# Causal attention from float32r operand pairs on 64-row halves of TensorE, in super-rows of 512 queries

### What is the reference?

```python
# b=2, s=4173, h=64, nh=4 heads, ne=4 experts, d=16
sx = jnp.einsum('bsh,ndh->bnsd', x, hl_w) + hl_b[None, :, None, :]
q = jnp.einsum('bnsd,neod->bneso', sx, wq)
k = jnp.einsum('bnsd,nod->bnso', sx, wk)
v = jnp.einsum('bnsd,nod->bnso', sx, wv)
causal = jnp.where(jnp.tril(jnp.ones((s, s), bool)), 0.0, -jnp.inf)
scores = jnp.einsum('bnesd,bntd->bnest', q, k) * d ** 0.5 + causal
att = jax.nn.softmax(scores, axis=-1)
qkv = jnp.einsum('bnest,bntd->bnesd', att, v)
# then a gate over the experts, layer norms, a small feed-forward part and a second gate
```

### Which lines change?

Queries and keys are split into two float32r parts instead of three bfloat16 ones, and three products of parts (48 rows) replace six; two more rows carry the maximum. The operands are held twice, on partitions 0 to 63 and 64 to 127, and matmuls alternate between the two halves of the array. The eight turns of the loop are unrolled into one list of steps, made by a small scheduling model with constants of its own. A step of the weights stream is now one key tile by 512 queries of one expert (a super-row of four query tiles), cut to the causal columns on the diagonal; the last tile, 77 tokens, takes 78 columns for each of four experts. Sums stay in one PSUM bank over a whole super-row. The maxima of a super-row are split by GpSimd, turned by VectorE in 32x32 blocks, written to memory and read back into the query tiles. Keys and values are double buffered by head. In the projection stage the third part falls away, and values go out to memory.

```diff
-            keys = sb(st, "keys", [P, PADDED], bf16)
-            ahead = sb(st, "ahead", [P, EARLY_KEYS], bf16)
...
+            keys = sb(st, "keys", [P, 2, PADDED], f32r)
+            query = sb(st, "query", [P, SLOTS, NE, BANK], f32r)
+            qtail = sb(st, "qtail", [P, NE, P], f32r)
...
+            v_in = [sem(f"v_in{k}") for k in range(2)]
+            q_in = [sem(f"q_in{k}") for k in range(SLOTS + 1)]
+            m_in = [sem(f"m_in{k}") for k in range(SLOTS + 1)]
+
+
+            spans = [(h, g) for h in range(HEADS) for g in ORDER]
+            rows_of = lambda g: [(t, 4 * g + t) for t in range(1 if g == TAIL else 4)]
+            bigs = [p for p, (h, g) in enumerate(spans) if g != TAIL]
+            slot_of = {p: bigs.index(p) % SLOTS if g != TAIL else SLOTS for p, (h, g) in enumerate(spans)}
+            nth_of = {p: bigs.index(p) // SLOTS if g != TAIL else h for p, (h, g) in enumerate(spans)}
...
+            def max_items(g, i):
+                full, w = (i + 1) // 4, (i + 1) % 4 * P
+                items = [(c, [[(e, 0)], [(e + 1, 0)]], BANK) for c in range(full) for e in (0, 2)]
+                if w == 3 * P:
+                    items += [(full, [[(e, 0)], [(e + 1, 0)]], w) for e in (0, 2)]
+                elif w:
+                    w = TAILQ if g == TAIL else w
+                    items += [(full, [[(0, 0), (1, w)], [(2, 0), (3, w)]], w)]
+                return items
+
+            def score_units(p):
+                h, g = spans[p]
+                if g == TAIL:
+                    return [[(p, j, None) for j in range(m, min(m + 4, TILES))] for m in range(0, TILES, 4)]
+                return [[(p, j, e) for e in range(NE)] for j in range(4 * g + 4)]
 
             class Plan:
-                def __init__(self, rows, with_weights):
-
...
+                            self.steps.append((kind, p))
...
+                            later += [x for x in (act, dve) if x > now]
+                            now = min(x for x in later if x > now)
+                            continue
+                        if "score" in ready and act - now < 1.2:
+                            pick = "score"
+                        elif "max" in ready and dve - now < 1.25:
+                            pick = "max"
+                        else:
+                            pick = next(k for k in ("av", "fold", "score", "max") if k in ready)
+                        if pick == "score":
+                            p, j, e = self.units[unit]
+                            h, g = spans[p]
+                            a = max(0, j - 4 * g)
+                            w = NE * TAILQ if g == TAIL else BANK - a * P
+                            masked = j >= 4 * g
+                            act_extras(act)
+                            self.ring.append(("score", unit))
+                            self.tile_of[unit] = tile = 1 - tile
+                            self.steps.append(("score", unit))
...
+                        elif pick == "max":
+                            p, t, i, (c, parts, w) = self.items[item]
+                            dve_extras(dve)
+                            self.steps.append(("max", item))
...
+                        elif pick == "av":
+                            self.steps.append(("av", av))
+                            now += 1.0
...
+                        elif step[0] == "turn":
+                            p = step[1]
+                            par, slot, nt = p % 2, slot_of[p], len(rows_of(spans[p][1]))
+                            sp.wait_ge(max_turned, p + 1)
+                            if p >= 2:
+                                sp.wait_ge(m_in[slot_of[p - 2]], 256 * nth_of[p - 2] + 256)
+                            sp.dma_start(maxima_dram[par, :, 0:nt * 32], nturned[:, par, 0:nt * 32].bitcast(fp32)).then_inc(max_out, 16)
+                            sp.wait_ge(max_out, 16 * (p + 1))
+                            src = maxima_dram[par].rearrange("(r x c e) (t q) -> x c e t r q", r=4, x=4, c=2, e=NE, t=4)[0]
+                            for base in (0, 64):
+                                to = (qtail if nt == 1 else query[:, slot])[base + K3:base + KM].bitcast(fp32)
+                                for c in range(2):
+                                    for e in range(NE):
+                                        sp.dma_start(to[c:c + 1, e, :].rearrange("c (t r q) -> c t r q", t=nt, r=4), src[c:c + 1, e, 0:nt])\
+                                            .then_inc(m_in[slot], 16)
 
...
+                        if step[0] == "rowmax":
+                            p = step[1]
+                            par, nt = p % 2, len(rows_of(spans[p][1]))
+                            full, high, low = nmax[:, par, 0:nt, :], nparts[:, par, 0:nt, 0:NE], nparts[:, par, 0:nt, NE:2 * NE]
+                            pool.wait_ge(row_max, p + 1)
+                            if p >= 2:
+                                pool.wait_ge(max_turned, p - 1)
+                            nc.gpsimd.tensor_copy(high, full).then_inc(max_high, 1)
+                            pool.wait_ge(max_high, p + 1)
+                            nc.gpsimd.tensor_tensor(low, full, high.bitcast(fp32), ALU.subtract).then_inc(max_split, 1)
...
+                        if step[0] == "score":
+                            n = step[1]
+                            p, j, e = plan.units[n]
+                            g = spans[p][1]
+                            c0, c1 = (0, NE * TAILQ) if g == TAIL else (max(0, j - 4 * g) * P, BANK)
+                            act.wait_ge(score_mm, n + 1)
+                            if n >= NP and (n == NP or plan.group_of[n - NP] != plan.group_of[n - NP - 1]):
+                                act.wait_ge(av_mm, plan.group_of[n - NP] + 1)
+                            nc.scalar.activation(prob[:, n % NP, c0:c1], ps_ring[plan.ring_use[step] % RING][:, c0:c1], ACT.Exp)\
+                                .then_inc(exp_done, 1)
+                        elif step[0] == "read":
...
+                        if step[0] == "max":
+                            n = step[1]
+                            p, t, i, (c, parts, w) = plan.items[n]
+                            par, each = p % 2, len(parts[0])
+                            e0 = parts[0][0][0]
+                            dve.wait_ge(max_mm, n + 1)
+                            if each == 1:
+                                src, dst = ps_max[n % 2][:, :].rearrange("p (b c) -> p b c", b=2)[:, :, 0:w], pmax[:, par, t, c, e0:e0 + 2]
+                            else:
+                                src = ps_max[n % 2][:, :].rearrange("p (b c) -> p b c", b=2)[:, :, 0:2 * w].rearrange(
+                                    "p b (k c) -> p b k c", k=2)
+                                dst = pmax[:, par, t, c, :].rearrange("p (b k) -> p b k", b=2)
+                            nc.vector.tensor_reduce(dst, src, AX.X, ALU.max).then_inc(max_read, 1)
...
+                        elif step[0] == "turn":
+                            p = step[1]
+                            par, w = p % 2, 32 * len(rows_of(spans[p][1]))
+                            dve.wait_ge(max_split, p + 1)
+                            if p >= 2:
+                                dve.wait_ge(max_out, 16 * (p - 1))
+                            nc.vector.transpose(nturned[:, par, 0:w].bitcast(fp32),
+                                                nparts[:, par, :, :].rearrange("p t c -> p (t c)")[:, 0:w].bitcast(fp32))\
+                                .then_inc(max_turned, 1)
...
+                        if step[0] == "max":
+                            n = step[1]
+                            p, t, i, (c, parts, w) = plan.items[n]
+                            h, g = spans[p]
+                            if t == 0 and c == 0 and parts[0][0][0] == 0:
+                                pe.wait_ge(q_in[slot_of[p]], 64 * nth_of[p] + 64)
+                                pe.wait_ge(k_in[h % 2], 64 * (h // 2) + 64)
+                            if n >= 2:
+                                pe.wait_ge(max_read, n - 1)
+                            cols = slice(t * P, (t + 1) * P)
+                            diag = c == g and (c * BANK + w >= i * P + TAILQ)
+                            d = i * P - c * BANK
+                            width = min(P, w - d)
+                            for k in range(len(parts[0])):
+                                for b in range(2):
+                                    e, off = parts[b][k]
+                                    last = nc.tensor.matmul(
+                                        ps_max[n % 2][:, b * BANK + off:b * BANK + off + w], query_of(p, 64 * b, K3, e, cols),
+                                        keys[64 * b:64 * b + K3, h % 2, c * BANK:c * BANK + w], start=True, stop=not diag)
+                                for a in range(2 if diag else 0):
+                                    for b in range(2):
+                                        off = parts[b][k][1] + d
```

(98 more changed lines are left out.)

667 lines of the change are left out of this document (268 added, 399 removed).

### What does the profiler show before the change?

The page is one execution under the profiler, slowest core; times in us unless marked ns, Lnnn a source line. Parts: engine busy times, 40 slices in busy tenths (PEclk is TensorE's granted clock), DMA queues, the critical chain, the costliest instruction groups (busy, mean ns, idle before and its releaser), DMA issues. The chain is left out here.

```text
span 4440.9 us, 66004 instructions
## 1 busy us (share of the span) xinstructions
PE 4001.5 (90%) x23128; PEld 1461.0 (33%) x23355; DVE 3315.2 (75%) x4096; ACT 2920.8 (66%) x5354; POOL 350.5 (8%) x1212
## 2 busy tenths in 40 slices
PE   5686999999999999999999999999999999999824
PEld 1463333333333333333333333333333333333313
DVE  7354778867886778678877787677867886778786
ACT  2414677767776777677777777677767776777621
POOL 5004000010001000000000000000010001000000
PEclk8658999999999999999999999999999999999965
DMA  1005000000000000000000000000000000000000
GB/s 57 19 1 178 21 8 5 5 22 8 8 5 22 8 8 5 19 12 5 8 11 16 8 5 8 22 8 5 5 22 8 8 5 19 12 8 5 12 0 20
DMA packets 55111, 69.56 MB, mean 16 GB/s; under 512 B 20825, under 2 KB 48601, under 8 KB 52217
## 3 DMA queue, kind: packets, MB, share of 16 engines
q1 hardware_dynamic: 54761, 65.03, 5.0%
HBM read 42.51 MB, written 22.48 MB: 15 GB/s over the span
## 5 line engine op out<-in xcount | busy, mean ns | idle before, releaser
L925 DVE TENSOR_REDUCE pmax<-ps_max 128x1 f32<-128x1024 f32 (+7 forms) x2472 | 2733.7, 1129 | 829.0 <-PE ps_max L1000 556.9
L883 ACT ACTIVATE prob<-ps_ring 128x512 f32<-128x512 f32 x4488 | 2453.8, 600 | 914.8 <-PE ps_ring L1017 808.6
L1017 PE MATMUL ps_ring<-query,keys 108*128 108x512 bf16 x4224 | 1450.5, 384 | 46.8 <-issue 35.8
L1000 PE MATMUL ps_max<-keys,query 96*128 96x512 bf16 (+3 forms) x4224 | 1217.0, 367 | 20.0 <-DVE pmax L925 9.8
L1029 PE MATMUL ps_ring<-prob,vhead 128*32 128x512 f32 x8976 | 1216.6, 605 | 4.9
L1017 PEld LDWEIGHTS ps_ring<-query,keys 108*128 108x128 bf16 x4224 | 371.0, 97 | 1277.8 <-ACT prob L883 893.2
L1000 PEld LDWEIGHTS ps_max<-keys,query 96*128 96x128 bf16 x4224 | 408.1, 98 | 382.3 <-DVE pmax L925 41.1
L855 POOL CAST mpart<-nmax 128x4 bf16<-128x4 f32 x272 | 54.5, 200 | 3438.2 <-DVE nmax L932 3415.2
L1029 PEld LDWEIGHTS ps_ring<-prob,vhead 128*32 128x32 f32 x8976 | 179.1, 108 | 410.0 <-ACT prob L883 325.1
L1003 PE MATMUL ps_max<-negs,identb 128*128 128x128 bf16 x1088 | 228.8, 221 | 0.0
L886 ACT ACTIVATE query<-ps_ring 12x512 bf16<-12x512 f32 x264 | 155.5, 589 | 98.9 <-PE ps_ring L1009 95.1
(11 more groups left out here) (175 smaller groups left out, 1837.3 us busy)
## 6 DMA issues: line engine op xcount, KB each, us to landing
query<-queries_scratch SPq DMA_DIRECT2D x402, 64.0 KB, 2.4
queries_scratch<-part SPq DMA_DIRECT2D x4, 3168.0 KB, 9.2
keys<-keys_scratch SPq DMA_DIRECT2D x18, 192.0 KB
keys_scratch<-part SPq DMA_DIRECT2D x1, 3168.0 KB, 9.2
keys<-keys_scratch SPq DMA_DIRECT2D x18, 128.0 KB
x_sb<-x_dram SPq DMA_DIRECT2D x2, 1024.0 KB, 8.4
tokens_scratch<-acc SPq DMA_DIRECT2D x8, 256.0 KB, 2.0
out_dram<-mix SPq DMA_DIRECT2D x2, 1024.0 KB
```

The costliest lines, as they stand in the source:

```text
L883: nc.scalar.activation(prob[:, n % NP, :], ps_ring[plan.bank_of[step]][:, :], ACT.Exp).then_inc(exp_done, 1)
L925: nc.vector.tensor_reduce(dst, src, AX.X, ALU.max).then_inc(max_read, 1)
L1000: last = nc.tensor.matmul(o, queries_of(i)[0:K6, e], source[0:K6, key0 + c:key0 + c + cw], start=True, stop=not diag)
L1017: last = nc.tensor.matmul(o, keys[0:KM, j * P:(j + 1) * P], queries_of(i)[0:KM], start=True, stop=(j < i))
```

### How fast was the old version?

| | |
|---|---|
| time, median of 3 | 4445.88 us (4443.7 to 4446.22) |
| profiled execution, span | 4440.9 us |
| TensorE matmul busy | 4001.5 us (90%), 23128 instructions |
| VectorE busy | 3315.2 us (75%), 4096 |
| ScalarE busy | 2920.8 us (66%), 5354 |
| GpSimd busy | 350.5 us (8%), 1212 |

### Did it help?

New time over old: 1.088, so slower.

| | before | after |
|---|---|---|
| time, median | 4444.79 us | 4832.57 us |
| ratio | | 1.088, 95% interval 1.086 to 1.090 |
| profiled execution, span | 4440.9 us | 4823.2 us |
| mean granted TensorE clock | 0.943 | 0.827 |
| TensorE matmul busy | 4001.5 us (90%) | 3796.3 us (79%) |

What follows compares the result with a forecast made beforehand. VectorE was to set the attention stage at 2.74 ms with its small extras; a 5% loss made this 2.87 ms, and the unchanged 711 us outside gave 3580 us, range 3450 to 3800.

Steps and rivals of the forecast that it cites:

- TensorE was the limit, and its work falls from 466 to about 320 us per head: Attention stage: TensorE, busy 3590 of 3700 us, falls to 130 + 155 + 35 us; about 450 if halves take turns.
- The price of a step: TensorE, attention: a second 512-column step adds 0.22 us (0.60 against 0.38), float32r assumed to cost what bfloat16 does.
- The weighted sums: TensorE, attention: four weighted sums take 1.07 us; 153 groups of sums were put at 155 us per head.
- The rival that made the kernel slower: TensorE: float32r steps at four times 0.22 us, 520 + 190 us per head, 6400 us in all; slower overall 0.07.
- VectorE's reductions need about 2.70 ms: VectorE, attention: reductions over the maxima fall from 309 to 289 per head, 2734 us to about 2.70 ms.
- the exponentials at most 2.72: ScalarE, attention: exponentials rise from 561 to 609 per head, at 0.56 us each at most 2.72 ms.
- The stage loses 5% over its busiest engine, 2.87 ms: Attention stage: VectorE's 2.74 ms plus 5% for three near-equal engines in fixed order, against 3% lost before.
- the 72 trips of the maxima through memory: Attention stage: maxima go out to memory and back 72 times, counted within the 5% loss.
- The 711 us outside the stage stay: Outside the attention stage: about 711 us before the change, taken as unchanged after it.
- The clock: Attention stage: TensorE's granted clock read as 0.99 before the change; no change to it was forecast.

### Why was the prediction wrong?

Forecast were 3580 us with a chance of 0.92 for faster; the kernel took 4833 us. The main cause of the slow-down is the waiting for transfers: with the maxima sent and the queries loaded only at the start, and everything else unchanged, the kernel took 4436 us, 397 less than the change and 0.998 of the time before. Without these waits the two kernels are level: the waits explain the slow-down, and that no gain was left without them has further causes, below.

- *TensorE was the limit, and its work falls from 466 to about 320 us per head, if the halves run side by side.* The price of a step was right. Two steps on the two halves took 0.39 us together, where one bfloat16 step took 0.38, and the next step started 0.23 us after the pair (0.22 was reckoned). The weighted sums were put at 155 us per head; 153 groups at the 1.07 us that were read are 164. TensorE's rows are busy for 3437 us in the stage, 430 per head, but matmuls overlap in them, so the 320 us were not measured as such. The rival that made the kernel slower, a float32r step at four times the cost, did not occur; the kernel became slower by another way. What the second half alone is worth is not shown: with all steps on the lower one the kernel took 7778 us, but at a granted clock of 0.50, which can account for the whole difference.
- *VectorE's reductions need about 2.70 ms, the exponentials at most 2.72.* Right: they were busy for 2.64 and 2.33 ms. No engine got more to do.
- *The stage loses 5% over its busiest engine, 2.87 ms.* This step failed. It took a sum of busy times for a duration and put a flat share on it, 0.13 ms for every wait, though it named the 72 trips of the maxima through memory; no row stood behind the share. The stage, from the first exponential to the last, took 4021 us, 1151 more than the 2870 that were forecast. Three terms make this up, taken off in this order; in another order their shares could differ.
  - Transfers, 397 us. One in-order queue sends a super-row's maxima back in sixteen reads of 0.65 us, 10.3 us in all; the first score comes 13.2 us after the block is turned, and the next queries wait behind the reads and then take some 12 us themselves. With six transfers per super-row instead of seventeen the kernel took 4618 us; with no round trip but for the first five super-rows 4535; with the loads alone gone 4603. Setting the scheduling model to the delays of the trace gave 4817, so this list did not hide them. The 397 us hold what the lower clock around the waits costs.
  - Streams out of step, 363 us. Four super-rows of queries fit into the buffers, super-rows differ up to eightfold in size, and so either the maxima or the scores run almost alone for some 20 us at a time, with ScalarE or VectorE idle. With nothing to send, the change's list took 4436 us, one made as if there were no limit of four, with the folds first, 4073. That list supposes that all queries are there from the start, which four buffers do not give; more buffers were not tried.
  - The group of four scores, the rest of about 390 us. With nothing to send and no limit the stage still took 3266 us. Four scores take 2.61 us, 0.26 more than VectorE's two items in it; 153 groups per head and eight heads are 3.2 ms. In the trace the fourth score waits 0.42 us for one of three banks, and behind 1.0 us of weighted sums the other two engines stand idle. That these set the period is read from the trace and not shown by a run; nothing that would shorten it was tried.
- *The 711 us outside the stage stay.* Wrong by 91 us: they became 802. The first exponential came at 564 instead of 466 us. TensorE stands still for 104 us while two heads of keys and values and the first queries are loaded through the same queue, where it waited 26 us before, and for 32 us more for the first maxima. The trace shows this; it was not tried apart. With the three terms above this makes about 1240 of the 1253 us between forecast and result.
- *The clock.* It was read from the stretch before the change, 0.99, and left there. It was 0.86 in the stage after, and 0.97 with the streams in step and nothing to send. It fell to 0.50 where TensorE stood still for a transfer (1.00 from 2556 to 2558 us, 0.60 from 2558 to 2560, where it stopped, 0.50 until its next step at 2577), and also where it had little but maxima to do (0.50 from 2520 to 2540 us with nothing sent, with VectorE busy for 16.9 and ScalarE for 5.6 of 20 us). The Trainium skill, in "TensorE: Matmul & The Clock Gate", section "HAM oscillation — how this bites in real kernels", describes a wait for a DMA that drops the clock anew at each block; the trace agrees at this wait of 19.2 us, behind which a group of weighted sums took 1.93 us instead of 1.07. At a shorter wait, of 6.7 us, the clock had fallen some 7 us before TensorE stopped: pairs of maxima steps alone took 0.79 us instead of 0.39. Filling the idle time with matmuls raised the mean clock from 0.90 to 0.94 and gave no time back; what the clock costs by itself in these kernels stays open.

### What carries over to other kernels?

A floor by busy time is a forecast only if the streams can overlap in that order: where a stage is cut into larger pieces, look at what one piece must wait for at its border, and how many pieces fit ahead. Price a trip through memory by its number of transfers on the queue that issues them (here 0.65 us for each of sixteen) and by what queues behind them, not by its bytes alone. When three engines come near the same load, the period of the smallest repeating group, with its waits for banks, is the price, not the busiest engine's share of it.

### What did the runs show of the hardware that was not expected?

With all steps of scores and maxima on the lower 64 rows TensorE was busy for 5978 of 6000 us and yet was granted 0.50 of its clock, 1.2 GHz, throughout; with the steps shared between the two halves, in the list without the limit of four, it was granted 1.00 in windows in which it was busy for 20 of 20 us. The busy share alone does not tell the two apart.

On the lower half alone, at that clock, a step took 0.62 us, and within a run of steps the next one began 0.43 us later, with its weight load (0.33 us) inside the time of the step ahead of it. In "TensorE: Matmul & The Clock Gate", section "The mechanism", the Trainium skill says that a weight load overlaps with running matmuls only where their row groups differ. This run does not agree: its steps of scores and maxima are all on the same rows.

One write and sixteen reads of 2 KB took 0.32 and 10.33 us to issue, while four writes and two reads with the same data took 2.83 and 0.53.
